# Keys and values of the second attention computed inside the first experts, and a second projection that makes the queries alone

**Profiler page.** How to read it: one execution, slowest core, us unless ns; L and a number is a source line. 1 busy time by engine, 2 the same in 40 slices (tenths; PEclk the granted TensorE clock), 3 DMA queues, 4 the chain that set the end, 5 groups by cost and what they waited for, 6 DMA issues and landing times. The chain is left out here.

```text
span 1114.4 us, 21015 instructions
## 1 busy us (share of the span) xinstructions
PE 882.2 (79%) x7061; PEld 774.7 (70%) x7061; DVE 695.3 (62%) x1650; ACT 509.2 (46%) x1177; POOL 330.4 (30%) x372
## 2 busy tenths in 40 slices
PE   6879998773787771667999867239999999999995
PEld 5856665662787661666666546129999999999994
DVE  7767783466555542776678565936666576656553
ACT  4516567241443421242566644215556455545542
POOL 3230000001222226630011120753444544444443
PEclk9857899855899985776589965559999999999998
DMA  9767840750334323876866044003244244242223
GB/s 250 226 138 101 109 64 3 251 175 14 115 116 135 105 76 108 134 218 133 112 91 88 2 161 152 0 20 105 43 115 116 51 114 120 43 114 48 42 39 42
DMA packets 79402, 113.95 MB, mean 102 GB/s; under 512 B 10077, under 2 KB 67549, under 8 KB 77021
## 3 DMA queue, kind: packets, MB, share of 16 engines
q1 hardware_dynamic: 64668, 87.81, 32.9%
q0 software_dynamic: 14656, 25.18, 11.8%
HBM read 66.56 MB, written 39.71 MB: 95 GB/s over the span
## 5 line engine op out<-in xcount | busy, mean ns | idle before, releaser
L205 PE MATMUL m1experts_pg<-m1experts_xh,m_gh 128*128 128x256 f32 x616 | 174.5, 283 | 7.6 <-DVE m1experts_xl L1712 4.2
L207 PE MATMUL m1experts_pg<-m1experts_xl,m_gh 128*128 128x256 f32 x616 | 172.8, 281 | 0.0
L206 PE MATMUL m1experts_pg<-m1experts_xh,m_gl 128*128 128x256 f32 x616 | 172.7, 280 | 0.0
L1541 POOL DMA_INDIRECT out<-m1experts_ys,m1experts_sidx x56 | 91.0, 1625 | 122.5 <-DMA out<-m1experts_ys,m1experts_sidx 93.6
L205 PEld LDWEIGHTS m1experts_pg<-m1experts_xh,m_gh 128*128 128x128 f32 x616 | 116.9, 190 | 10.8 <-DVE m1experts_xl L1712 6.0
L206 PEld LDWEIGHTS m1experts_pg<-m1experts_xh,m_gl 128*128 128x128 f32 x616 | 117.0, 190 | 0.0
L207 PEld LDWEIGHTS m1experts_pg<-m1experts_xl,m_gh 128*128 128x128 f32 x616 | 116.9, 190 | 0.0
L647 DVE TENSOR_REDUCE a1attend_mx<-a1attend_sc 128x2 f32<-128x512 f32 x128 | 79.5, 683 | 23.0 <-PE a1attend_sc L577 22.9
L647 DVE TENSOR_REDUCE a0attend_mx<-a0attend_sc 128x2 f32<-128x512 f32 x128 | 79.5, 683 | 22.1 <-PE a0attend_sc L577 22.1
L1666 ACT ACTIVATE m1experts_sg<-m1experts_pg 128x256 f32<-128x256 f32 x140 | 53.3, 381 | 85.2 <-PE m1experts_pg L207 77.1
L1725 DVE TENSOR_TENSOR m1experts_hl<-m1experts_hf,m1experts_hh 128x256 fp32r<-128x256 f32 x140 | 59.2, 423 | 50.9 <-ACT m1experts_hh L1673 50.9
(11 more groups left out here) (364 smaller groups left out, 2444.6 us busy)
## 6 DMA issues: line engine op xcount, KB each, us to landing
m_graw<-in_gu SPq DMA_DIRECT2D x8, 1344.0 KB, 6.6
placed<-all_zeros SPq DMA_DIRECT2D x2, 3968.0 KB, 20.2
placed<-m0experts_ys SPq DMA_DIRECT2D x20, 256.0 KB, 2.7
m_draw<-in_dn SPq DMA_DIRECT2D x8, 640.0 KB, 7.6
m_graw<-in_gu SPq DMA_DIRECT2D x8, 512.0 KB, 3.7
a0heads_qs<-qh SPq DMA_DIRECT2D x24, 128.0 KB, 4.5
a0heads_ks<-kh SPq DMA_DIRECT2D x24, 128.0 KB, 7.6
a1heads_qs<-qh SPq DMA_DIRECT2D x24, 128.0 KB, 4.0
```

The source lines that it names most:

```text
L205: pe.matmul(out, lh, rh, start=start and a == 0, stop=False)
L206: pe.matmul(out, ll, rh, start=False, stop=False)
L207: last = pe.matmul(out, lh, rl, start=False, stop=stop and a == n - 1)
L1541: pool.indirect_dma_start(out=acc[t % len(acc)], out_offset=bass.IndirectOffsetOnAxis(ap=sidx[:, t:t + 1], axis=0), in_=ys[:, t, :], in_of ...
```

**Timings so far.**

- measured, median of 3: 1120.87 us (1108.14 to 1124.85)
- the profiled execution's own time: 1116.19 us
- its span, mean granted TensorE clock: 1114.4 us, 0.844
- PE / PEld busy: 882.2 us (79%) / 774.7 us (70%)
- DVE / ACT / POOL busy: 695.3 (62%) / 509.2 (46%) / 330.4 us (30%)
- mean DMA rate: 102 GB/s

**Computes.**

```python
x = x + xattn0(layernorm(x), ctx)            # q from x; k, v from ctx; with output projection
x = x + ffn0(layernorm(x))                   # 8 experts, inner 256, top 2 of each token
q = heads(layernorm(x) @ Wq + bq); k = heads(ctx @ Wk + bk); v = heads(ctx @ Wv + bv)
x = x + merge(softmax(q @ k.T / 4) @ v)      # second attention, no output projection
x = x + ffn1(layernorm(x))                   # 8 experts, inner 672, up to 6 of each token
```

**Patch.** A new class `Context` computes keys and values of the second attention in the first experts. Its weights are loaded at the end of the routing stage. Batch e is made with expert e: PE runs its 24 matmuls behind the down products of the opening pair, ACT and DVE make high and low parts of the keys, DVE adds the bias to the values, SP stores the keys to HBM with the next opening, and POOL splits the context of the next batch. The second projection becomes `project_q`: keys and values are gone from it, the first three batches' keys are loaded from HBM at its start, all gathers are issued in one row, and each batch's queries are made in the order normalise, transpose, split, multiply, store. `attend` no longer loads the keys of batch 2.

```diff
--- before.py
+++ after.py
@@ -158,8 +158,8 @@
 
 
 
-    def __init__(self, m, parts):
-        self.parts = parts
+    def __init__(self, m, parts, direct_k=DIRECT):
+        self.parts, self.direct_k = parts, direct_k
         self.qs = [m.sb(f"qs{n}", [P, NP, S], F32R) for n in range(NBUF)]
         self.ks = [m.sb(f"ks{n}", [P, NP, S], F32R) for n in range(NBUF)]
         self.q_in, self.k_in = m.sems("q_in", NBUF), m.sems("k_in", NBUF)
@@ -176,8 +176,9 @@
                 row = 64 * j + HD * r
                 sp.dma_start(bufs[b % NBUF][row:row + HD, :, :].bitcast(F32), src).then_inc(done, 16)
 
-    def load(self, sp, b):
-        for n, done in enumerate((self.q_in, self.k_in)):
+    def load(self, sp, b, which=(0, 1)):
+        for n in which:
+            done = (self.q_in, self.k_in)[n]
             for j in range(2):
                 for part in range(2):
                     src = self.parts[2 * n + part][b, j].rearrange("(d p) s -> d p s", p=NP)
@@ -190,10 +191,10 @@
                 sp.dma_start(self.ks[n][row:row + 1, :, :].bitcast(F32), ones[:]).then_inc(done, 16)
 
     def wait(self, eng, b):
-        loads = b // NBUF + (b % NBUF >= DIRECT)
-        if loads:
-            eng.wait_ge(self.q_in[b % NBUF], 96 * loads)
-            eng.wait_ge(self.k_in[b % NBUF], 96 * loads)
+        for done, direct in ((self.q_in, DIRECT), (self.k_in, self.direct_k)):
+            loads = b // NBUF + (b % NBUF >= direct)
+            if loads:
+                eng.wait_ge(done[b % NBUF], 96 * loads)
 
 
 def three_products(pe, out, lhs, rhs, terms, start, stop):
...
+def project_q(nc, tag, x_sb, ctx_sb, ident, wqh, wql, src, bqk, operands, placed):
...
+                for b in range(DIRECT + 1):
+                    operands.load(sp, b, (1,))
+                sp.wait_ge(ones_made, 1)
+                operands.load_ones(sp, ones, ones_in)
+                for b in range(B):
+                    u, i = b % 2, b // 2
+                    for part, (tile, ready) in enumerate(((qh[u], qh_ready[u]), (ql[u], ql_ready[u]))):
+                        sp.wait_ge(ready, 2 * i + 2)
+                        if b < DIRECT:
+                            for j in range(2):
+                                operands.stack(sp, 0, b, part, j, tile[:, j, :].bitcast(F32), q_stored[u])
+                        else:
+                            sp.dma_start(parts[part][b].rearrange("j r s -> r j s"),
+                                         tile[:].bitcast(F32)).then_inc(q_stored[u], 16)
+                sp.wait_ge(ones_in, 16 * 2 * NBUF)
+                for u in range(2):
+                    sp.wait_ge(q_stored[u], stored_by(B // 2))
+
+            @block.gpsimd
+            def _(pool):
+                pool.memset(ones[:], 1.0).then_inc(ones_made, 1)
+                for g in range(GROUPS):
+                    for t in range(GT * g, GT * (g + 1)):
+                        for r in range(RANKS):
+                            pool.indirect_dma_start(
+                                out=terms[r][g][:, t - GT * g, :], out_offset=None, in_=slots,
+                                in_offset=bass.IndirectOffsetOnAxis(ap=where[:, NT * r + t:NT * r + t + 1], axis=0)
+                                ).then_inc(x_in[g], 16)
+
+            @block.vector
+            def _(dve):
+                def total(g):
+
+                    dve.wait_ge(x_in[g], 16 * RANKS * GT)
+                    for r in range(RANKS):
+                        for t in range(GT * g, GT * (g + 1)):
+                            dve.scalar_tensor_tensor(out=x_sb[:, t, :], in0=terms[r][g][:, t - GT * g, :],
+                                                     scalar=share[:, r, t:t + 1], in1=x_sb[:, t, :],
+                                                     op0=ALU.mult, op1=ALU.add).then_inc(summed, 1)
+                        dve.wait_ge(summed, GT * (RANKS * g + r + 1))
+
+                dve.wait_ge(w_hi, 1)
+                dve.tensor_tensor(wql[:], raw[:], wqh[:], ALU.subtract).then_inc(w_lo, 1)
+                dve.wait_ge(biases, 16)
+                for b in range(B):
+                    u, i = b % 2, b // 2
+                    if u == 0:
+                        total(i)
+                        norm.statistics(dve, x_sb, i)
+                    dve.wait_ge(xh_ready[u], i + 1)
+                    wait(dve, q_mm[u], i)
+                    dve.tensor_tensor(xl[u][:], pt[u][:], xh[u][:], ALU.subtract).then_inc(xl_ready[u], 1)
+                    dve.wait_ge(qh_ready[u], 2 * i + 2)
+                    wait(dve, q_stored[u], stored_by(i))
+                    for j in range(2):
+                        dve.scalar_tensor_tensor(out=ql[u][:, j, :], in0=pq[u][:, j, :], scalar=bqk_sb[:, j:j + 1],
+                                                 in1=qh[u][:, j, :], op0=ALU.add, op1=ALU.subtract).then_inc(ql_ready[u], 1)
+
+            @block.scalar
+            def _(act):
+                act.wait_ge(w_in, 16)
+                act.activation(wqh[:], raw[:], ACT.Copy).then_inc(w_hi, 1)
+                act.wait_ge(biases, 16)
+                for b in range(B):
+                    u, i = b % 2, b // 2
+                    if u == 0:
+                        norm.root(act, i)
+                    wait(act, xt_ready[u], i)
+                    for t in range(TB):
+                        norm.normalise(act, xn[u][:, t, :], x_sb, TB * b + t, i).then_inc(xn_ready[u], 1)
+                    act.wait_ge(xt_ready[u], i + 1)
+                    wait(act, q_mm[u], i)
+                    act.activation(xh[u][:], pt[u][:], ACT.Copy).then_inc(xh_ready[u], 1)
+                    act.wait_ge(q_mm[u], i + 1)
+                    wait(act, q_stored[u], stored_by(i))
+                    for j in range(2):
+                        act.activation(qh[u][:, j, :], pq[u][:, j, :], ACT.Identity,
+                                       bias=bqk_sb[:, j:j + 1]).then_inc(qh_ready[u], 1)
+
+            @block.tensor
+            def _(pe):
+                for b in range(B):
+                    u, i = b % 2, b // 2
+                    pe.wait_ge(xn_ready[u], 2 * i + 2)
+                    wait(pe, xl_ready[u], i)
+                    for t in range(TB):
+                        for c in range(FC):
+                            done = pe.transpose(pt[u][:, c, t * P:(t + 1) * P], xn[u][:, t, c * P:(c + 1) * P], ident[:])
+                    done.then_inc(xt_ready[u], 1)
+                    if b == 0:
+                        pe.wait_ge(w_lo, 1)
+                    pe.wait_ge(xl_ready[u], i + 1)
+                    wait(pe, ql_ready[u], 2 * i)
+                    for j in range(2):
+                        done = three_products(
+                            pe, pq[u][:, j, :],
+                            (lambda c: wqh[:, c, j * P:(j + 1) * P], lambda c: wql[:, c, j * P:(j + 1) * P]),
+                            (lambda c: xh[u][:, c, :], lambda c: xl[u][:, c, :]), range(FC), True, True)
+                    done.then_inc(q_mm[u], 1)
...
+class Context:
...
+    def banks(self, m):
+        self.pk = m.ps("c_pk", [P, 2, S])
+        self.pv = m.ps("c_pv", [P, TB, D])
+
+    def load(self, sp):
+        for n, w in enumerate((self.wk, self.wv)):
+            sp.dma_start(self.raw[n][:], w.rearrange("(c p) n -> p c n", p=P)).then_inc(self.w_in, 16)
+        sp.dma_start(self.bqk_sb[:], self.bqk).then_inc(self.w_in, 16)
+        sp.dma_start(self.bvb[:], self.bv.partition_broadcast(P)).then_inc(self.w_in, 16)
+
+    def weights_high(self, act):
+        act.wait_ge(self.w_in, 64)
+        for n in range(2):
+            act.activation(self.hi[n][:], self.raw[n][:], ACT.Copy).then_inc(self.w_hi, 1)
+
+    def weights_low(self, dve):
+        for n in range(2):
+            dve.wait_ge(self.w_hi, n + 1)
+            dve.tensor_tensor(self.lo[n][:], self.raw[n][:], self.hi[n][:], ALU.subtract).then_inc(self.w_lo, 1)
+
+    def split(self, pool, b):
+        wait(pool, self.v_mm, b)
+        c = self.c_sb[:, :, b * S:(b + 1) * S]
+        pool.tensor_copy(self.ch[:], c).then_inc(self.ch_ready, 1)
+        pool.wait_ge(self.ch_ready, b + 1)
+        pool.tensor_tensor(self.cl[:], c, self.ch[:], ALU.subtract).then_inc(self.cl_ready, 1)
+
+    def products(self, pe, b):
+        if b == 0:
+            pe.wait_ge(self.w_lo, 2)
+        pe.wait_ge(self.cl_ready, b + 1)
+        wait(pe, self.kl_ready, 2 * b)
+        for j in range(2):
+            done = three_products(
+                pe, self.pk[:, j, :],
+                (lambda c: self.hi[0][:, c, j * P:(j + 1) * P], lambda c: self.lo[0][:, c, j * P:(j + 1) * P]),
+                (lambda c: self.ch[:, c, :], lambda c: self.cl[:, c, :]), range(FC), True, True)
+        done.then_inc(self.k_mm, 1)
+        wait(pe, self.v_ready, TB * b)
+        for t in range(TB):
+            done = three_products(
+                pe, self.pv[:, t, :],
```

(143 more changed lines are left out.)

20 lines of the change are left out of this document (19 added, 1 removed).

**Forecast.** It took the gather's pace to bound the first experts and a latency chain over ACT, PE and DVE the second projection. Experts 17 plus projection 9 is 26 us; allowing a little for overlap, 1144 us, range 1124 to 1162 us.

**After the run.** Run time went up by 3.0%.

The changed kernel took 1145.14 us, median of 4 runs (1137.94 to 1151.24), against 1116.84 us for the kernel before (1108.14 to 1124.85, 4 runs). The ratio is 1.0298, 95% interval 1.0239 to 1.0358: about 3% slower; the two medians are 28.3 us apart. The profiled execution took 1145.89 us.

A forecast was written before the change was run, and what follows sets the result against it.

The forecast's parts named there:

- The chain in the projection: Second projection: sum and statistics 6.9 us, then batches of 8.2 and 7.3 us end to end; 22.4 us a group, 89.6 us for four.
- The prediction's subtraction: Second projection: 89.6 us against 75.7 us before, with gathers some 2 us sooner and a low clock, given as net plus 9 us.
- The low clock: Second projection: shorter bursts of PE keep its clock low in the likeliest case; part of the net plus 9 us.
- strongest way to the other side: PE's clock stays up in the projection, a group takes 17 us, the stage gives back 15 us, experts hide all but 8: 1114 us.
- The start of the projection: Start of the second projection: gathers in one row, without the splits between them, start some 2 us sooner.
- projection term: Second projection: its whole share of the forecast, net plus 9 us.
- The experts: First experts: 24 us of new matmuls, up to 1.4 us per batch hidden in gather waits; 13 to 24 us left, 17 taken.
- The attention: First and second attention and the last experts keep their work; no time was added for them.

**Why the time was forecast rightly, and which of its steps missed.**

**The main cause.** The change took more than half of PE's matmuls out of the second projection, and that stage became longer, because the new projection does its steps one after another. From the first sum of the gathered rows to the last low part of the queries it took 91.1 us, against 75.7 before, with 128 matmuls in place of 296. When only the old order of VectorE and ScalarE was put back (the next group's sum and statistics behind the first batch's low part, the next batch normalised ahead of the query's high part), that stretch fell to 64.3 us and the whole kernel from 1.030 to 1.002 of the time before. So the serial order costs 26.8 us: with it the stretch is 15.4 us longer than before the change, without it 11.4 us shorter. The 15.4 us are about half of the 29.7 us between the two profiled executions. The other large part, 11.1 us, is the later start of the stage, and it is still there when the order is put back.

**The chain in the projection: right.** The prediction summed one group, the sum and statistics and two batches end to end, to 22.4 us and four groups to 89.6 us. Measured were 91.1 us. Its extra 1.5 us lie mostly in a table load of ScalarE (1.28 us) that now stands in the first group's chain, between the statistics and the root. The prediction's subtraction doesn't come out, though: 89.6 less the 75.7 of before, less 2 us for an earlier start, is 11.9 us, and the prediction wrote 9. No row stands behind that difference of 3 us.

**The low clock: right as a condition, smaller as a cause.** The forecast held the clock low in that stage; it was granted 0.57 of full speed, that is mostly the 1.2 GHz level, where the kernel before had 0.75. With useless matmuls that kept PE busy in its gaps the clock was 0.90 and the stretch 81.9 us, still 6.2 us above the old one. The Trainium skill, "TensorE: Matmul & The Clock Gate", section "What's actually happening", says that the throttled state is the default and activity releases it. By that rule filling the gaps should raise the clock, and the trace agrees, 0.57 to 0.90. The prediction's strongest way to the other side was a clock that stays up, a group of 17 us and a stage that gives 15 us back. At 0.90 a group still took 20.3 to 20.6 us and the stretch fell by 9.2 us, so in this order the clock alone would not have brought it.

**The start of the projection: missed.** The prediction let the gathers start some 2 us sooner and took those off, for a projection term of plus 9 us. The stage cost 26.5 us more from the end of the experts to the last low part. The gathers were issued 1.1 us sooner after the experts, but the first sum began 23.9 us after the first of them, against 11.7 before. The cause is the 18 loads of keys, 128 KB each, 2.3 MB in all, that the new projection issues at the same moment: the DMA engines were busy all the time (share 1.00), and a gather took 13 us to land. With the loads held back behind the first group's gathers, it took 2.7 us, as in the kernel before, and the first sum came 11.5 us after the first gather. The Trainium skill, "DMA: Bandwidth & Descriptors", section "Queues, rings and completion order", says that each DMA engine goes round between the queues that have work for it, and drains a whole packet of one before it switches. So SyncE's loads and GpSimd's gathers, though issued from different queues, share the same engines; the trace agrees, with 1.62 MB moved for SyncE's queue and 0.52 MB for GpSimd's in the 14 us from 431 to 445 us.

**The experts: priced too high.** For the 24 matmuls of each of eight batches the prediction took 17 us, with 13 to 24 as bounds. The experts' stretch grew by 4.1 us, in a kernel with that part alone by 3.6 us, and over all six profiled kernels that have this part by 2.9 to 7.7 us, against one execution of the kernel before. Where the expected cost went can be read from PE's busy time: its idle time in the stage fell from 31.6 to 20.4 us, 11.2 us hidden, 8.8 of them in the waits for gathered rows. That is as much as the prediction's lower bound allowed (eight waits of 1.4 us). But busy time grew by 15.3 us only, and not by the 24 that 192 matmuls at 0.127 us make. The clock of the stage was 0.97 in place of 0.92, so that all its matmuls together took less: 0.138 us each for 804 of them before, 0.127 us each for 996 after. The step that failed is thus the one that priced the new matmuls at the full clock and left the old ones at their old time. By the times this part costs 4 to 16 us, more than the trace has; that difference stays open.

**The attention: not in the sum.** The prediction left the second attention as it was. Its code is the same but for one batch's key loads, and it took 133.4 us in place of 139.3, at a clock of 0.87 in place of 0.82.

So that 1144 us came out within 2 us of the measured 1145 us is in part luck. The forecast lies 23 us above the 1120.87 us that were then known of the kernel before; measured were 28 us, above a median that one more run had brought down to 1116.84 us. And within the sum two missed terms stood against each other: 13 us too much for the experts, and 17 us too little for the projection. Of these 17, 12 are the key loads' contention, 3 the subtraction that doesn't come out, and the rest the chain and the start that came less early than assumed. The attention gave 6 back, and 4 us between the two profiled executions lie ahead of the first experts. Direction and mechanism of the largest term were right.

**Where the hoped gain went.** With the better order the stretch is 11.4 us shorter than before the change, with more than half of the stage's matmuls gone. But the first sum still waits 11 to 12 us longer for its rows, and the experts cost 4 us or more (7.7 in that kernel's trace), so the kernel only comes back to where it was. Holding back the loads as well didn't help: DVE then idled 10.3 us for the second group's rows, and from the first gather to the last low part it took 86.1 us against 87.6. Loading the keys elsewhere, ahead of the projection or in the attention, wasn't tried.

**What to carry to other kernels.**

Work that is taken out of a stage brings nothing if what is left is done one step after another: here the stage was 15.4 us longer with less work, and 11.4 us shorter once the order was put back. Look at what stood in the gaps and at the order of the engines' steps, and keep the next step's preparation ahead of this step's last part. A product that moves from on-chip buffers to a round trip through HBM brings its loads back at the new place; if they are issued together with the transfers that the next step waits for, they delay them, here from 2.7 to 13 us each. Work put into a stage in which PE waits can cost less than its duration: here 24 us of matmuls lengthened the stage by 3 to 8 us, as they filled waits and the stage's granted clock was higher with them.

**What the runs showed of the hardware that was not expected.**

The second attention has the same matmuls in all the kernels here. Its time was shorter where its granted clock was higher, and that clock was higher where PE had been granted less in the projection ahead of it:

| projection's clock | attention's clock | attention, us | kernel |
|---|---|---|---|
| 0.54 | 0.89 | 131.6 | changed, key loads held back |
| 0.57 | 0.87 | 133.4 | changed |
| 0.60 | 0.87 | 133.2 | old order and loads held back |
| 0.67 | 0.83 | 138.4 | old order put back |
| 0.75 | 0.83 | 139.1 | before, with the context also in the experts |
| 0.75 | 0.82 | 139.3 | before |
| 0.90 | 0.77 | 145.6 | changed, PE's gaps filled |

Seven profiled executions stand in one order but for 0.2 us, over 14 us of attention. That the earlier activity is the cause isn't shown: one execution of each was profiled, and no kernel was made to test it. The nearest to a test is the pair of the changed kernel with and without the useless matmuls in the projection, 145.6 and 133.4 us. If it is the cause, a stage with an idle PE costs less in the end than its own rows say, and filling PE's gaps costs time in the stage behind.
